# Layer 0 of a compressed interaction network: the last three of seven contraction blocks in three fp32r products

## The diff under test

The contractions of blocks 0 to 3 (tiles 0 to 15) stay fp32. For blocks 4 to 6 (tiles 16 to 27) ScalarE's copy is rounded to fp32r and written to a tile of `PH[:, 1]`, VectorE subtracts it from the PSUM bank and writes the low part to `PL[:, 1]` (`z_rest`), and TensorE multiplies three times. The weights of those blocks are split once, into tile 3 of `PH[:, 0]` and `PL[:, 0]`. All contractions run three tiles behind the transposes, instead of two. A PSUM bank of these 12 tiles is free once VectorE has read it. The splits of the weights of layers 1 and 2 are placed at other tiles, and the last quarter of layer 2's moves into step 4 (ScalarE) and step 3 (VectorE) of layer 1.

```diff
@@ -51,7 +51,9 @@
 NT = D // TD
 NTZ = 4
 NZF = 4
-LAG = 2
+LAG = 3
+SPLIT = 4
+SPLIT_TILE = NT * SPLIT
 TBANKS = [list(range(g, min(g + 4, SMALL))) for g in range(0, 16, 4)] + [[16, 17, 18], [19]]
 
 
@@ -204,9 +206,10 @@
         low_made, low_ready, selw_in, spread = (sem(n) for n in ("low_made", "low_ready", "selw_in", "spread"))
         top_ready, mask_ready, oh_ready = sem("top_ready"), sem("mask_ready"), sem("oh_ready")
         picked, masked, x_ready = sem("picked"), sem("masked"), sem("x_ready")
-        w0_folded = sem("w0_folded")
+        w0_folded, w0h_ready, w0l_ready = sem("w0_folded"), sem("w0h_ready"), sem("w0l_ready")
         wh_ready, w1l_ready, w2l_ready = sem("wh_ready"), sem("w1l_ready"), sem("w2l_ready")
         z_made, z_turned, zf_ready, z_used = (sem(n) for n in ("z_made", "z_turned", "zf_ready", "z_used"))
+        zl_ready = sem("zl_ready")
         p0h_ready, p0l_ready, sq0_ready, sq0_summed = (
             sem(n) for n in ("p0h_ready", "p0l_ready", "sq0_ready", "sq0_summed"))
         norm0 = sem("norm0")
@@ -228,6 +231,17 @@
         def tile_of(t, j):
 
             return t[:, TD * j:TD * j + TD, :].rearrange("p d b -> p (d b)")
+
+        def z_high(n):
+
+            return tile_of(PH[:, 1], n % NT)
+
+        def z_low(n):
+            return tile_of(PL[:, 1], n % NT)
+
+        W0H = tile_of(PH[:, 0], NT - 1)[:, 0:(NBLK - SPLIT) * O]
+        W0L = tile_of(PL[:, 0], NT - 1)[:, 0:(NBLK - SPLIT) * O]
+        W0_SPLIT = W0A[:, SPLIT * O:]
 
         def cut(q):
 
@@ -379,10 +393,14 @@
                     act.wait_ge(z_turned, n + 1)
                     if n >= NZF:
                         act.wait_ge(z_used, n - NZF + 1)
-                    nc.scalar.copy(ZF[0:r, n % NZF, :], TZ[n % NTZ][0:r, :]).then_inc(zf_ready, 1)
+                    dst = ZF[:, n % NZF, :] if n < SPLIT_TILE else z_high(n)
+                    nc.scalar.copy(dst[0:r], TZ[n % NTZ][0:r, :]).then_inc(zf_ready, 1)
                     if n in (8, 10, 12, 14):
                         weight_high(0, n // 2 - 4)
-                    if n in (16, 19, 22, 25):
+                    if n == 6:
+                        act.wait_ge(w0_folded, 2)
+                        nc.scalar.copy(W0H, W0_SPLIT).then_inc(w0h_ready, 1)
+                    if n in (17, 20, 23):
                         weight_high(1, n // 3 - 5)
             for j in range(NT - 1):
                 p0_high(j)
@@ -442,6 +460,8 @@
                         p0_high(NT - 1)
                     if n == 4 and u == 0:
                         square0(NT - 1)
+                    if n == 2 and u == 4:
+                        weight_high(1, 3)
                     if n == 0 and u == 2:
                         take_root(0)
                     if n == 1 and 3 <= u < D + 3:
@@ -557,12 +577,29 @@
             pick_sum(4)
             pick_sum(5)
             products(6)
-            for c in range(7, len(FIRST)):
-                products(c)
-                weight_low(0, c - 7)
-            weight_low(0, 3)
-            for q in range(WCUT):
-                weight_low(1, q)
+            def z_rest(n):
+                r = ROWS[n // NT]
+                dve.wait_ge(zf_ready, n + 1)
+                if n >= SPLIT_TILE + NT:
+                    dve.wait_ge(z_used, n - NT + 1)
+                high = tile_of(PHf[:, 1], n % NT)
+                nc.vector.tensor_tensor(z_low(n)[0:r], TZ[n % NTZ][0:r, :], high[0:r], ALU.subtract).then_inc(zl_ready, 1)
+
+            products(7)
+            dve.wait_ge(w0h_ready, 1)
+            nc.vector.tensor_tensor(W0L, W0_SPLIT, tile_of(PHf[:, 0], NT - 1)[:, 0:(NBLK - SPLIT) * O],
+                                    ALU.subtract).then_inc(w0l_ready, 1)
+            weight_low(0, 0)
+            products(8)
+            weight_low(0, 1)
+            products(9)
+            weight_low(0, 2)
+            for n in range(SPLIT_TILE, NT * NBLK):
+                z_rest(n)
+                if n == SPLIT_TILE:
+                    weight_low(0, 3)
+                if n in (20, 23, 26):
+                    weight_low(1, (n - 20) // 3)
 
             def finish0(j):
                 dve.wait_ge(p0h_ready, j + 1)
@@ -675,6 +712,8 @@
                         t_low(u - 3)
                     if b == 2 and u >= SUMD + 1 and u % SUMD == 1:
                         part_sum(u - 2)
+                    if b == 3 and u == 6:
+                        weight_low(1, 3)
                     if b == 0 and u == SUM0 // NBANK:
                         dve.wait_ge(s0_summed, 1)
                         nc.vector.reduce_sum(S0, U[SUM0 % NRING][:].rearrange("o (d b) -> o b d", d=TD),
@@ -714,8 +753,10 @@
                 r = ROWS[i]
                 if j == 0:
                     pe.wait_ge(z_made, NEEDS[i])
-                if n >= NTZ:
+                if NTZ <= n < SPLIT_TILE + NTZ:
                     pe.wait_ge(zf_ready, n - NTZ + 1)
+                elif n >= NTZ:
+                    pe.wait_ge(zl_ready, n - NTZ - SPLIT_TILE + 1)
                 for e in range(TD):
                     ins = nc.tensor.transpose(TZ[n % NTZ][0:r, BC * e:BC * e + BC],
                                               Z[:, STARTS[i]:ENDS[i], TD * j + e], EYE)
@@ -724,9 +765,17 @@
             def contract(n):
                 i, j = divmod(n, NT)
                 r = ROWS[i]
-                pe.wait_ge(zf_ready, n + 1)
-                nc.tensor.matmul(T0[j][:], W0[0:r, i, :], ZF[0:r, n % NZF, :], start=(i == 0),
-                                 stop=(i == NBLK - 1)).then_inc(z_used, 1)
+                if i < SPLIT:
+                    pe.wait_ge(zf_ready, n + 1)
+                    nc.tensor.matmul(T0[j][:], W0[0:r, i, :], ZF[0:r, n % NZF, :], start=(i == 0),
+                                     stop=False).then_inc(z_used, 1)
+                else:
+                    pe.wait_ge(zl_ready, n - SPLIT_TILE + 1)
+                    cols = slice(O * (i - SPLIT), O * (i - SPLIT) + O)
+                    nc.tensor.matmul(T0[j][:], W0H[0:r, cols], z_high(n)[0:r], start=False, stop=False)
+                    nc.tensor.matmul(T0[j][:], W0L[0:r, cols], z_high(n)[0:r], start=False, stop=False)
+                    nc.tensor.matmul(T0[j][:], W0H[0:r, cols], z_low(n)[0:r], start=False,
+                                     stop=(i == NBLK - 1)).then_inc(z_used, 1)
 
             pe.wait_ge(selw_in, 16)
             pe.wait_ge(low_ready, 1)
@@ -750,6 +799,8 @@
                 turn(n)
                 if n - LAG in (0, 2 * NT):
                     pe.wait_ge(w0_folded, 1 if n == LAG else 2)
+                if n - LAG == SPLIT_TILE:
+                    pe.wait_ge(w0l_ready, 1)
                 if n >= LAG:
                     contract(n - LAG)
             for n in range(NT * NBLK - LAG, NT * NBLK):
```

## The program it belongs to

```python
e = stack([tbl_f[ids[:, f]] for f in range(39)], axis=1)        # 1024 x 39 x 16, float32
prev = x = e
for k in range(3):                                              # 128 units each
    z = einsum('bmd,bhd->bdmh', x, prev).reshape(b, 16, m * h)
    t = transpose(einsum('bdc,co->bdo', z, w[k]) + b[k], (0, 2, 1))
    t = t / sqrt(sum(t * t, axis=(-2, -1), keepdims=True))
    logit.append(t); prev = t
z = sum(concatenate(logit, axis=1), axis=-1)                    # 1024 x 384
h = relu(concatenate([z, dense_ctx], axis=1) @ W_top1 + b_top1)
y = relu(h @ W_top2 + b_top2) @ W_top3
```

## Where the time went without the edit

| what | value |
|---|---|
| median of 3 executions | 299.61 us (299.23 to 319.72) |
| the profiled execution, its own time | 299.02 us |
| span of its slowest core | 297.1 us (cores 292.1 to 297.2 us) |
| TensorE matmul (PE) busy | 279.3 us, 94% |
| TensorE weight load (PEld) busy | 224.7 us, 76% |
| VectorE (DVE) busy | 246.7 us, 83% |
| ScalarE (ACT) busy | 223.6 us, 75% |
| GpSimd (POOL) busy | 222.3 us, 75% |

### Profiler output for the unedited kernel

One profiled execution on the slowest core, in us unless ns is written; L12 is line 12 of the kernel. 1 busy time (PEld: TensorE's weight loads), 2 busy tenths in 40 slices (PEclk: granted clock), 3 DMA queues, 4 the chain that ended last, 5 costly groups with the idle time before them and its releaser, 6 DMA issues.

```text
span 297.1 us, 4996 instructions; the slowest of 8 cores (292.1 to 297.2 us)
## 1 busy us (share of the span) xinstructions
PE 279.3 (94%) x1298; PEld 224.7 (76%) x1298; DVE 246.7 (83%) x799; ACT 223.6 (75%) x775; POOL 222.3 (75%) x214
## 2 busy tenths in 40 slices
PE   1838999999999999999999999989999999999996
PEld 1726666668878888888888888868888888888885
DVE  0499596379699699889889888999899899989982
ACT  1003587789879688988888888859988888888831
POOL 4658700038979989899998999859998999999930
PEclk9995999999999999999999999999999999999999
DMA  6510887050000000000000000000000000000000
GB/s 162 145 42 7 205 269 232 9 172 12 0 2 2 1 2 0 1 1 2 0 1 1 2 0 1 2 2 0 0 2 2 0 0 4 0 0 0 4 0 0
DMA packets 4190, 9.57 MB, mean 32 GB/s; under 512 B 1223, under 2 KB 1949, under 8 KB 4162
## 3 DMA queue, kind: packets, MB, share of 16 engines
q1 hardware_dynamic: 3266, 8.57, 9.5%
q0 software_dynamic: 608, 0.16, 0.7%
q10 hardware_dynamic: 288, 0.52, 0.6%
HBM read 9.25 MB, written 0.00 MB: 31 GB/s over the span
## 4 chain that ended last, share of the span: by engine, by line
PE 66%; DVE 4%; issue 0%; ACT 0%
PE bank L814 21%; PE bank L816 21%; PE bank L815 20%; DVE ARENA L656 2%; PE bank L856 1%; PE bank L844 1%; PE bank L787 1%; PE bank L781 1%; PE bank L854 1%; PE bank L881 1%; DVE rb L589 0%; PE bank L875 0%; DVE ARENA L635 0%; DVE ra L587 0%; DVE ARENA L624 0%
## 5 line engine op out<-in xcount | busy, mean ns | idle before, releaser
L300 POOL TENSOR_TENSOR ARENA<-ARENA 128x512 f32<-128x512 f32 x188 | 195.0, 1065 | 22.4 <-ACT ARENA L438 17.7
L438 ACT ACTIVATE ARENA<-bank,emb 128x128 f32<-128x128 f32 x636 | 180.0, 385 | 21.3 <-PE bank L816 18.1
L656 DVE SCALAR_TENSOR_TENSOR ARENA<-bank,emb,ARENA 128x128 f32<-128x128 f32 x518 | 149.7, 345 | 5.5 <-PE bank L816 2.8
L814 PE MATMUL bank<-WH,PH 128*128 128x512 f32 x320 | 125.9, 393 | 0.0
L816 PE MATMUL bank<-WH,PL 128*128 128x512 f32 x320 | 123.5, 386 | 0.0
L815 PE MATMUL bank<-WL,PH 128*128 128x512 f32 x320 | 122.9, 384 | 0.0
L814 PEld LDWEIGHTS bank<-WH,PH 128*128 128x128 f32 x320 | 60.1, 188 | 13.0 <-ACT ARENA L438 0.4
L816 PEld LDWEIGHTS bank<-WH,PL 128*128 128x128 f32 x320 | 60.1, 188 | 12.3
L815 PEld LDWEIGHTS bank<-WL,PH 128*128 128x128 f32 x320 | 60.2, 188 | 11.3 <-issue 0.2
L382 ACT COPY ARENA<-bank 112x512 f32<-112x512 f32 (+2 forms) x28 | 16.4, 587 | 26.7 <-PE bank L720 26.7
L283 POOL DMA_INDIRECT emb<-in_tbl,idx x19 | 23.3, 1227 | 11.8 <-issue 4.6
(11 more groups left out here) (86 smaller groups left out, 142.6 us busy)
## 6 DMA issues: line engine op xcount, KB each, us to landing
ARENA<-in_w SPq DMA_DIRECT2D x8, 624.0 KB, 5.5
ARENA<-in_wt SPq DMA_DIRECT2D x1, 768.0 KB
ARENA<-in_near ACTq DMA_DIRECT2D x2, 256.0 KB, 3.7
ARENA<-in_near SPq DMA_DIRECT2D x2, 256.0 KB
ARENA<-in_wt SPq DMA_DIRECT2D x1, 512.0 KB
ARENA<-in_w0a SPq DMA_DIRECT2D x1, 448.0 KB
ARENA<-in_w0b SPq DMA_DIRECT2D x1, 448.0 KB
ARENA<-in_near SPq DMA_DIRECT2D x1, 320.0 KB
```

What stands on the lines that cost most here:

```text
L300: return nc.gpsimd.tensor_tensor(dst, one, two, ALU.add)
L438: ins = nc.scalar.activation(V[:, v % NV, O * i:O * i + O], U[place(g) % NRING][:, O * i:O * i + O], ACT.Copy, scale=X[:, m, u % D:u % D + 1])
L656: nc.vector.scalar_tensor_tensor(dst, U[place(g) % NRING][:, O * i:O * i + O], X[:, m, u % D:u % D + 1], ZERO[:] if fresh else accD[:, u % ...
L814: nc.tensor.matmul(dst, PH[:, k, d, :], WH[:, k, cols], start=True, stop=False)
```

## On the chip

Change in run time: -0.46%.

The kernel takes 297.98 us (median of 6 executions) against 299.20 us of the kernel before (6 executions). The ratio is 0.9954 with a 95% interval of 0.9939 to 0.9969, so by the ratio it is 1.4 us faster, 0.9 to 1.8 us, well within 2%.

A forecast was written before the change was run, and what follows sets the result against it. TensorE was taken to set the pace, with VectorE full at the end of layer 0. Of 2.2 us offered about 1.2 reach layer 1, which pays 0.3: 299.5 - 1.2 + 0.3 = 298.6 us, range 297.0 to 300.3.

The forecast's parts named there:

- an earlier start of layer 1 carries to the end: From layer 1 on, TensorE is busy 40.00 of 40.00 us, so the 1.2 us reaching layer 1's start last to the end.
- TensorE is offered 12 x 0.18 = 2.2 us: In layer 0, 12 contractions of 0.86 us become 12 of 0.68 us on TensorE, offering 2.2 us.
- VectorE is full, and its last subtraction comes 1 us behind: In layer 0's changed tiles, VectorE has 14.3 us of work against TensorE's 13.4, its last subtraction ending about 1 us later.
- The split of layer 0's result holds layer 1 up: At layer 0's end, this split queues behind VectorE's last subtraction and releases layer 1; about 1.2 of 2.2 us get through.
- Layer 1 pays 0.3 us for the split it takes over: Inside layer 1, a moved weight split (1.46 us on VectorE, a cast on ScalarE) may pass on some 0.3 us of delay.
- The extra tile of lag only reorders work: In layer 0, the third tile of lag only changes the order of TensorE's work; no gain was put on it.
- The way to the other side: In layer 0 and layer 1, fp32r products between fp32 transposes lose more than they gain and splits stop TensorE: about 303 us.

## Review

### Why the prediction was right, and where its sizes were off

The main cause of the outcome is the shorter contraction on TensorE. An fp32 contraction of 512 columns held TensorE for 0.86 us, three fp32r products hold it for 0.68 us behind one another and 0.78 us between transposes, which in turn take 0.36 instead of 0.44 us. From the transposes of tile 5 to the second product of layer 1 the kernel before needs 32.73 us (counted with the same number of contractions) and the kernel after 31.20 us, and with the fp32 contraction alone put back into the new schedule 32.72 us. The kernel took 297.98 us against 299.20, ratio 0.9954 (0.9939 to 0.9969).

The forecast was 298.6 us in a range of 297.0 to 300.3, a gain of 0.9 us on 299.5; 1.4 us were measured, on 299.20. Its main line held: TensorE is offered a cheaper contraction, VectorE takes part of that back at the last tile, and an earlier start of layer 1 carries to the end. Two of its steps did not come about, and two sizes were off:

- **TensorE is offered 12 x 0.18 = 2.2 us.** It was 1.95: the nine tiles that have transposes between them went from 1.30 to 1.143 us (48.48 to 58.77 us in the kernel after, 1.41 us saved), and the three contractions at the end from 0.86 to 0.68 (0.54 us saved). The prediction took the distance of three products in an unbroken run of them; the first product behind fp32 transposes takes 0.31 us instead of 0.23, and the transposes give most of that back, so that a tile takes 1.143 us where the prediction's sum had 1.12.
- **VectorE is full, and its last subtraction comes 1 us behind.** This was the step with the largest miss: TensorE waited 0.32 us and lost 0.11 more at the product behind the wait, 0.43 in all. Nor was VectorE full: between its first and its last subtraction it stood idle five times for ScalarE's copy, 1.3 us in all. The sum took the durations 0.70 and 1.46 us of the records; back to back, the subtractions start 0.60 us apart (two of them in 1.28 us) and a subtraction follows a weight split after 1.37 us. That is 12 x 0.60 + 4 x 1.37 = 12.7 us of work and not 14.3. What TensorE waited for was the weight split in front of the last subtraction: with that one moved into layer 1 too, it waited nowhere and the stretch was 30.76 us, 0.44 less. The Trainium skill, "VectorE: DVE Perf Modes", section "The DRAIN you can't avoid", says that a next operation that isn't held starts earlier; the 0.60 us between starts of operations of 0.69 us agree.
- **The split of layer 0's result holds layer 1 up.** It did not: it began at 60.31 us, took about 0.7 us for the first tile, and the last contraction ran until 61.25 us anyway. It does hold layer 1 up once a weight split stands in front of it: with the last weight split put back from layer 1 to that place, layer 1 waited 1.06 us and the stretch grew by 1.34 us. So the cheaper contraction keeps its 1.53 us only because that split was moved away; the prediction had the move as a cost alone.
- **Layer 1 pays 0.3 us for the split it takes over.** It paid nothing. From the second product of layer 1 to the end there are 234.7 us before and after, 234.8 us with that split out of layer 1, and 234.6 us with another one put in. VectorE was busy for 36.29 of 40 us there before, and the rest was enough.
- **The extra tile of lag only reorders work.** Alone in the kernel before it gave a ratio of 0.9997 (0.9978 to 1.0016). What the prediction did not see is what it is for: with the new products and two tiles of lag the ratio was 0.9985 (0.9965 to 1.0005), the stretch was 0.94 us longer, and on a core with a late gather waits of up to 2.05 us for VectorE came up.

The misses partly cancel. TensorE was offered 0.25 us less than forecast; VectorE took 0.6 us less of it, and layer 1 took 0.3 us less. That makes 1.53 us in the traces where the sum had 0.9, and it is luck in part that the forecast came as near as that. The way to the other side that the prediction gave, products between transposes that lose more than 0.18 us each, did not come about: between transposes the three products take 0.10 us more than in an unbroken run and the transposes 0.08 us less, so a tile loses 0.02 us.

What stays open: how much of the 0.4 us that a second moved split gave in the trace shows in the times. With two splits in layer 1 the ratio was 0.9938 (0.9924 to 0.9952), and its interval overlaps that of the change. It also stays open why the cores of one execution start layer 0 up to 4 us apart.

### What to carry to other kernels

Where TensorE has no waits, price a change of products by the distance between starts, and price the operations of VectorE that it brings in the same way, not by their durations. Work that another engine does ahead of a hand-over between stages can cost nearly its full length there (1.34 us for a split that takes 1.37; the next one moved gave 0.44) and may be free a few microseconds later: look for what stands in the queue in front of the operation that the next stage waits for. A longer lag that gains nothing today is slack for the day when the chain between the two halves gets an operation longer.

### What the runs showed of the hardware

The cores do not start layer 0 alike. In the kernel before, cores 4, 5 and 7 waited 6.1 to 6.5 us at the first transposes and cores 0 to 3 only 4.2, but their VectorE waited 2.0 to 2.9 us for a gather later; in the kernel after the parts fell to other cores. In the kernel before such a gather cost TensorE nothing: the stretch was 31.87 us, within 0.01, on all cores whichever way they had started. With fp32 contractions and a lag of three, gathers that were 3.7 to 4.2 us late lengthened it by 0.3 to 1.0 us on cores 1 to 3. With the subtractions on VectorE a shorter delay is enough: in the kernel after the stretch of core 5, whose gather was 2.4 us late, was 33.41 us instead of 31.20. It did not set the time only because that core had come to the transposes of tile 5 at 25.46 us, 4.8 us before the slowest one.

In the kernel after with a lag of two, the granted clock of TensorE on core 1 was 0.50 (1.2 GHz) from 50 to 52 us, behind a wait of 2.05 us and one of 0.50 us, and 1.00 (2.4 GHz) again by 54 us; products that start 0.23 us apart at the upper level started 0.42 us apart. In the kernel after itself, core 5 waited 0.83 and 0.50 us at the same two places and its clock stayed at 1.00. The Trainium skill, "TensorE: Matmul & The Clock Gate", section "What's actually happening", names 1.2 GHz as the state of an idle array and 2.4 GHz as that of a busy one. The trace agrees: 0.50 behind the waits, 1.00 again behind products without one.
